# A graph-attention layer and a graph-sum layer: projecting the nodes by W0 before the attention sum instead of after it

## The chip, the core and the metric

The kernel runs on one NeuronCore of one Trainium2 chip. Its engines work side by side and meet at semaphores: TensorE (PE in the profile; PEld is its weight load), VectorE (DVE), ScalarE (ACT), GpSimdE (POOL) and SyncE (SP, which here only starts transfers). The metric is the device time of one execution in microseconds (us). The kernel before took 392.75 us (median of 3 runs, 392.48 to 392.75).

## The reference

4096 nodes with 128 features, and a 4096 x 4096 adjacency of 0 and 1. Two layers, each behind a layer norm and a relu, each added to x:

```python
h = jnp.maximum(_layernorm(x, axis=-1), 0.0)
x = x + _L0_gnn_ref(h, adj, L0_gnn_W, L0_gnn_a)      # attention
h = jnp.maximum(_layernorm(x, axis=-1), 0.0)
x = x + _L1_gnn_ref(adj, h, adj, L1_gnn_W, L1_gnn_b) # relu((adj @ h) @ W1 + b1)

# inside the attention layer
h = x @ W.T
s_i = h @ a1
s_j = h @ a2
e = jax.nn.leaky_relu(s_i[:, None] + s_j[None, :], negative_slope=0.2)
att = jnp.where(adj > 0, e, jnp.asarray(NEG_INF, dtype=e.dtype))
h_prime = jax.nn.softmax(att, axis=1) @ h
```

The exponential of a leaky relu splits into two products: where s_i + s_j > 0 the weight of neighbour j for node i is E_i F_j, elsewhere it is another pair of factors. So the sum over neighbours is one 0/1 matrix product for the positive neighbours and one for the others, each scaled per node afterwards. The softmax's denominator is one more column of the same products. Since the sum is linear, W can be applied to the summed rows or to the neighbours' rows; the kernel before does the first.

## The kernel before, in words

The nodes are cut into 32 tiles of 128 (NJ). The attention's target nodes are taken in 8 groups of 512 (NG), each of 4 blocks of 128 (NB); the neighbours are summed in 8 chunks of 4 tiles (NCH). A chunk of a group is 16 pairs of a block and a neighbour tile.

**Opening.** SP loads x, DVE takes the statistics, POOL the deviations (rs), ACT writes the centred and relu'd rows (hc). PE turns the first three groups of 512 nodes (`turn_x`, L825, 128 x 128 transposes) and multiplies them by two columns made of W0 and a (`cols`, L831), which gives the scores of the first 12 tiles; DVE makes the scores of the other 20 by row products (L515). The scores go through PE once to become a row (`first_row`, L837), which ACT copies to `s_row` (L423). The largest score is spread over all partitions by one product of ones (L860), and with it the factors F, and G = F times rs, are made.

**X.** ACT writes the upper half of hc times G as fp16 into XA and XB (`high_of_f`, L418), DVE the rest (`low_of_f`, L584): 258 columns per neighbour tile, with the denominator's column.

**Masks.** ACT (3 of 4 tiles, L382) and DVE (1 of 4, L574) write a key per pair, and DVE ands it with the adjacency M: `pos` (L618) and `neg` (L625). Both are kept for two chunks, so `pos` of a chunk waits until PE is done with the chunk two earlier.

**Sums on PE** (`chunk`). In group 0 a pair costs one product of 258 columns (L884) and two of 129 (L890, L892), all in the bank acc[b]. In groups 1 to 7 blocks 0 to 2 put the second mask's sum into a bank of their own, aux[b], with one product of 258 columns (L887); block 3 keeps the two of 129, because aux[3] is in use for the group ends. Between group 0's chunks PE also sums hc times rs over 22 tiles (`sum_hn`, L810; 13 of them before the first chunk); DVE adds the other 10 (L595), and PE spreads that sum (L934). It serves nodes without neighbours.

**Group end.** For every block ACT scales the sums out of the banks (L389, L392), DVE adds the lower halves (L636, L642, L647). DVE joins the two parts (L654) and makes 1/denominator. PE then turns the group's 512 rows (`turn`, L919, after chunk 1 of the next group), ACT copies them to uT (L397), PE multiplies them by W0 transposed (`project`, L925, after chunk 2), and DVE adds the result to x (L670, after chunk 4), from which the second layer's rows h2 are made (ACT L402 and L407, DVE L691).

**Second layer.** After group 7 PE runs `aggregate` (L969): 640 products of h2 with the adjacency, in rounds, with the projection by W1 (L952) and the stores behind. The turning and projection of group 7 stand inside round 0.

The order on each engine is the order of the code; nothing plans it. The matrix products that work on fp32 (L810, L816, L825, L831, L837, L919, L925, L952) appear in the trace as two products each, except the transposes, which appear once.

Of the kernel before, what the change touches and what calls it, by code (L numbers as in the profile page):

```python
# [34 lines left out]
ALU = mybir.AluOpType  # L35
# [26 lines left out]
SC = 4096.0  # L62
EPS = 1e-5
# [31 lines left out]
def gat_sum_kernel(nc, x_in, adj_in, w0_in, w0t_in, a_in, w1_in, b1_in, out, s_dram):  # L95
    with ExitStack() as ctx:
# [40 lines left out]
        hsum = sb("hsum", [P, F], F32)  # L137
# [11 lines left out]
        v = sb("v", [P, PAIRED * W], F32)  # L149
# [22 lines left out]
        def sems(names):  # L172
# [5 lines left out]
        w_here, w0_here, a_here = sems("w_here w0_here a_here")  # L178
# [7 lines left out]
        ht_turned, ht_by_act, ht_by_dve, cols_summed, scores_made = sems(  # L186
            "ht_turned ht_by_act ht_by_dve cols_summed scores_made")
# [13 lines left out]
        hsum_steps, lone_summed, lone_made = sems("hsum_steps lone_summed lone_made")  # L201
# [9 lines left out]
        dve_epi, u_whole, u_turned, ut_here, att_made, x1_made, var_made, pool_epi, devs_made = sems(  # L211
            "dve_epi u_whole u_turned ut_here att_made x1_made var_made pool_epi devs_made")
# [8 lines left out]
        gmv3 = gmv[:, :].rearrange("p (j k) -> p j k", k=2)  # L221

# [12 lines left out]
        def _(sp):  # L235
# [4 lines left out]
            sp.dma_start(w0t[:, :], w0t_in).then_inc(w_here, 16)  # L240
# [20 lines left out]
        def _(pool):  # L261
# [65 lines left out]
            p.tensor_scalar(rsc[:, :], rs[:, :], SC, 0.0, ALU.mult, ALU.add).then_inc(rsc_made, 1)  # L327
# [27 lines left out]
        def _(act):  # L355
# [5 lines left out]
            for q in range(XQ):  # L361
# [10 lines left out]
                if q == 2:  # L372
                    act.wait_ge(si_turned, 1)
                    a(s_turned[0:NB, :], aux[0][0:NB, 0:P], ACT.Copy).then_inc(s_turned_made, 1)
# [12 lines left out]
            def high_part(g, b):  # L387
# [35 lines left out]
            a(s_row[:, 0:IG], aux[0][:, :], ACT.Copy).then_inc(row_made, 1)  # L423
# [3 lines left out]
            keys(0, 1, end=2)  # L427
            act.wait_ge(less_max, 1)
# [3 lines left out]
            for k, X in enumerate((XA, XB)):  # L432
                a(X[:, :, 0, F], Fs[:, k * NJ:(k + 1) * NJ], ACT.Copy, scale=SC).then_inc(f_high, 1)
            act.wait_ge(g_made, 1)
            high_of_f(0)
            high_of_f(1)
            keys(0, 1, first=2)
            for c in range(NCH - 1):
                high_of_f(2 * c + 2)
                high_of_f(2 * c + 3)  # L440
                if c:
# [7 lines left out]
            def group(g):  # L449
# [4 lines left out]
                for c in range(2, NCH):  # L454
                    keys(g, c)
                    if c == 4:
                        turned(g - 1)
# [13 lines left out]
            turned(NG - 1)  # L471
# [10 lines left out]
        def _(dve):  # L482
# [38 lines left out]
            def turned_x(g):  # L521
                dve.wait_ge(ht_turned, g + 1)
                dv.tensor_copy(hT[:, g * IG:(g + 1) * IG], acc[g][:, :]).then_inc(ht_by_dve, 1)

            cols = aux[1][:, 0:2 * NT * NB].rearrange("p (j k) -> p j k", k=2)
# [53 lines left out]
            def low_of_f(m):  # L579
                c, k = divmod(m, 2)  # L580
                X = (XA, XB)[k]
                dve.wait_ge(xab_high, m + 1)
                for j in range(c * NB, (c + 1) * NB):
                    last = dv.scalar_tensor_tensor(X[:, j, 1, 0:F], hc[:, j * F:(j + 1) * F],  # L584
# [3 lines left out]

            def node_sum(c):
                for k in range(BESIDE[c]):  # L590
                    m = sum(BESIDE[:c]) + k
                    j = SUMS[-1] + m
                    if m:
                        dve.wait_ge(hsum_steps, m)
                        dv.scalar_tensor_tensor(hsum[:, :], hc[:, j * F:(j + 1) * F], rs[:, j:j + 1], hsum[:, :],  # L595
                                                ALU.mult, ALU.add).then_inc(hsum_steps, 1)
                    else:
                        dv.tensor_scalar(hsum[:, :], hc[:, j * F:(j + 1) * F], rs[:, j:j + 1], None,
                                         ALU.mult).then_inc(hsum_steps, 1)
# [32 lines left out]
            def gather(g, blocks, paired=True):  # L632
# [5 lines left out]
                for b in blocks:  # L638
                    if paired and b < PAIRED:
                        vb = v[:, b * W:(b + 1) * W]  # L640
                        dve.wait_ge(v_high, g * PAIRED + (b + 1 - PAIRED))
# [23 lines left out]
            def residual(g):  # L665
                dve.wait_ge(att_made, g + 1)
                dve.wait_ge(dve_epi, g * EPI + 2)
                for b in range(NB):
                    xb = x[:, ds(g * IG + b * F, F)]
                    last = dv.scalar_tensor_tensor(xb, aux[3][:, b * F:(b + 1) * F], rv[:, b:b + 1], xb,  # L670
# [42 lines left out]
            for k, X in enumerate((XA, XB)):  # L713
                last = dv.scalar_tensor_tensor(X[:, :, 1, F], Fs[:, k * NJ:(k + 1) * NJ], SC, X[:, :, 0, F],
# [5 lines left out]
            for c in range(NCH - 1):  # L720
                keys(0, c + 1, c + 1)
                low_of_f(2 * c + 2)
                node_sum(c + 1)
                split_pos(0, c + 1, c + 1)
                low_of_f(2 * c + 3)
                split_neg(0, c + 1, c + 1)
# [3 lines left out]
            def group(g, late=False):  # L730
# [8 lines left out]
                if not paired:  # L739
                    dve.wait_ge(lone_summed, 1)  # L740
# [288 lines left out]
```

## Time and profile before

| what | value |
|---|---|
| median of 3 runs | 392.75 us |
| the profiled execution, its own time | 392.65 us |
| its span, first to last instruction | 390.8 us |
| PE busy / DVE busy / ACT busy | 97% / 59% / 51% |
| first chunk's first product | 25.24 us |
| group 1's first product | 59.60 us |
| first product of the second layer | 267.97 us |

The 1.9 us between span and time lie around the profiled instructions. A busy row of PE contains products that overlap: each is listed with some 0.27 us, but they start every 0.11 us, so starts of rows are what to compare. "Idle before" in brackets at the end of a timeline row is what the engine waited for.

### The profile page before, as it was taken

To read this page: it belongs to the slowest core of one execution; us is meant where nothing else is said; L and a number is where in the kernel's file an instruction comes from. 1 tells how busy PE (TensorE), PEld (TensorE's weight loads), DVE (VectorE), ACT (ScalarE), POOL (GpSimd) and SP (SyncE) were. 2 spreads that over 40 slices of the span, in tenths; PEclk is the share of its full clock that TensorE was granted. 3 is DMA by queue.
4 is the path that set the end of the run, shared out by engine and by line. 5 is a ranking of instruction groups with operands and counts; after the bars stand their busy time and mean duration, and the time that the engine had idled before them with its cause. 6 is when DMAs were issued, how large, how long until landed. Compare 5 with 4: busy or idle time off the path is not lost.

```text
span 390.8 us, 8519 instructions
## 1 busy us (share of the span) xinstructions
PE 378.0 (97%) x3299; PEld 300.3 (77%) x3299; DVE 228.8 (59%) x744; ACT 199.5 (51%) x434; POOL 73.2 (19%) x137
## 2 busy tenths in 40 slices
PE   3998999999999999999999999999999999999996
PEld 2987899989989988988988988986545554554596
DVE  5989999888768768768768768764210310110112
ACT  4999987576596586686686686642200000000010
POOL 3951220151240140101221130010432000000000
PEclk9999999999999999999999999999999999999999
DMA  7699999729999399105688674000199991000000
GB/s 242 59 106 140 108 108 108 81 72 146 107 107 107 30 88 107 20 0 52 56 80 73 62 70 37 0 0 0 14 107 106 124 125 40 27 27 2 27 29 29
DMA packets 15327, 27.57 MB, mean 71 GB/s; under 512 B 1992, under 2 KB 2888, under 8 KB 15176
## 3 DMA queue, kind: packets, MB, share of 16 engines
q0 software_dynamic: 11520, 20.98, 55.3%
q1 hardware_dynamic: 3496, 6.24, 4.8%
q8 instruction: 12, 0.20, 0.2%
q10 hardware_dynamic: 288, 0.07, 0.1%
q14 instruction: 11, 0.09, 0.1%
HBM read 88.08 MB, written 2.11 MB: 231 GB/s over the span
## 4 chain that ended last, share of the span: by engine, by line
PE 91%; DVE 7%; DMA 1%; ACT 1%; issue 0%; SPq 0%; DVEq 0%
PE aux L969 28%; PE acc L884 28%; PE aux L887 19%; PE acc L892 5%; PE acc L890 4%; DVE XAB L584 2%; PE acc L952 2%; PE aux L925 2%; DMA x<-x_dram 1%; DVE M L515 1%; PE aux L919 1%; DVE neg L625 1%; DVE st L499 1%; PE acc L825 1%; DVE pos L618 1%
## 5 line engine op out<-in xcount | busy, mean ns | idle before, releaser
L884 PE MATMUL acc<-XAB,pos 128*128 128x258 f16 x1008 | 225.1, 273 | 2.2 <-DVE neg L625 2.2
L887 PE MATMUL aux<-XAB,neg 128*128 128x258 f16 x672 | 151.0, 272 | 0.0
L382 ACT ACTIVATE key<-s_row,bsj 128x512 fp8e4<-128x512 f32 x192 | 123.6, 710 | 32.9 <-DVE neg L625 32.8
L884 PEld LDWEIGHTS acc<-XAB,pos 128*128 128x128 fp8e4 x1008 | 98.4, 98 | 11.9 <-DVE neg L625 2.7
L969 PE MATMUL aux<-M,h 128*128 128x512 fp8e4 x384 | 84.2, 379 | 0.0
L892 PE MATMUL acc<-XAB,neg 128*128 128x129 f16 x336 | 74.9, 223 | 0.0
L890 PE MATMUL acc<-XAB,neg 128*128 128x129 f16 x336 | 73.7, 219 | 0.0
L887 PEld LDWEIGHTS aux<-XAB,neg 128*128 128x128 fp8e4 x672 | 65.4, 97 | 8.0
L969 PEld LDWEIGHTS aux<-M,h 128*128 128x128 f16 x384 | 37.5, 98 | 43.5
L618 DVE TENSOR_TENSOR pos<-M,key 128x512 uint32<-128x512 uint32 x64 | 44.2, 691 | 38.3 <-PE acc L892 27.9
L791 DVE TENSOR_TENSOR tt<-acc,b 128x128 f32<-128x128 f32 x32 | 7.3, 284 | 90.6 <-PE acc L952 90.6
L478 ACT ACTIVATE uT<-aux 128x512 f32<-128x512 f32 (+2 forms) x10 | 5.1, 512 | 99.4 <-PE aux L969 92.1
L283 POOL DMA_DIRECT2D M<-adj_dram x64 | 35.7, 568 | 68.3 <-DVE neg L625 42.6
L625 DVE TENSOR_TENSOR neg<-M,pos 128x512 uint32<-128x512 uint32 x64 | 44.2, 691 | 1.9
L892 PEld LDWEIGHTS acc<-XAB,neg 128*128 128x128 fp8e4 x336 | 32.7, 97 | 4.3
L890 PEld LDWEIGHTS acc<-XAB,neg 128*128 128x128 fp8e4 x336 | 32.4, 96 | 0.8
L574 DVE TENSOR_SCALAR key<-s_row,nsj 128x512 uint8 (+1 forms) x64 | 29.8, 475 | 0.0
L969 PE MATMUL aux<-XAB,h 128*128 128x128 fp8e4 (+2 forms) x256 | 28.8, 272 | 0.0
L294 POOL TENSOR_SCALAR gve<-gmv 128x4 f32<-128x4 f32 x8 | 2.4, 297 | 132.8 <-DVE gmv L685 132.8
L969 PEld LDWEIGHTS aux<-XAB,h 128*128 128x128 f16 x256 | 19.9, 98 | 8.3
L402 ACT ACTIVATE tt<-x,gnm 128x128 f32<-128x128 f32 x32 | 10.2, 390 | 28.8 <-POOL grs L297 28.8
L389 ACT ACTIVATE u<-acc,Es 128x129 f32<-128x129 f32 x32 | 11.7, 368 | 16.8 <-PE aux L887 13.8
(103 smaller groups left out, 307.2 us busy)
## 6 DMA issues: line engine op xcount, KB each, us to landing
M<-adj_dram POOLq DMA_DIRECT2D x64, 256.0 KB, 12.0
XAB<-adj_dram POOLq DMA_DIRECT2D x16, 256.0 KB, 18.9
x<-x_dram SPq DMA_DIRECT2D x8, 256.0 KB, 4.5
out_dram<-x SPq DMA_DIRECT2D x7, 256.0 KB, 2.3
s_row<-s_dram SPq DMA_DIRECT2D x1, 1280.0 KB, 7.1
s_row<-s_dram SPq DMA_DIRECT2D x1, 512.0 KB, 8.7
out_dram<-x SPq DMA_DIRECT2D x1, 128.0 KB, 1.7
out_dram<-x SPq DMA_DIRECT2D x2, 64.0 KB, 1.8
```

The costliest lines, as they stand in the source:

```text
L283: pool.dma_start(to[:, c * CH:(c + 1) * CH].bitcast(F8), adj_in[g * P:(g + 1) * P, c * CH:(c + 1) * CH]).then_inc(adj_here[c], 16)
L382: last = a(key[:, o + k * IG:o + (k + 1) * IG].bitcast(F8), s_row[:, g * IG:(g + 1) * IG], ACT.Relu, bias=bsj[:, j:j + 1], scale=BIG, satu ...
L389: a(u[:, b * W:(b + 1) * W], acc[b][:, 0:W], ACT.Copy, scale=Es[:, ds(g * NB + b, 1)]).then_inc(u_high, 1)
L402: last = a(tt[:, b * F:(b + 1) * F], x[:, ds(g * IG + b * F, F)], ACT.Relu, bias=gnm[:, b:b + 1], scale=SC)
L574: last = dv.tensor_scalar(key[:, o + k * IG:o + (k + 1) * IG], s_row[:, ds(g * IG, IG)], nsj[:, j:j + 1], float(KEY), ALU.is_gt, ALU.mult)
L618: dv.tensor_tensor(pos[:, o:o + CH].bitcast(U32), m, key[:, o:o + CH].bitcast(U32), ALU.bitwise_and).then_inc(pos_made, 1)
L625: dv.tensor_tensor(neg[:, o:o + CH].bitcast(U32), m, pos[:, o:o + CH].bitcast(U32), ALU.bitwise_xor).then_inc(neg_made, 1)
L884: mm(acc[b][:, 0:2 * W], dp, XA[:, j, :, :].rearrange("p k w -> p (k w)"), start=first, stop=end, skip_group_check=True)
L887: last = mm(aux[b][:, 0:2 * W], dn, XB[:, j, :, :].rearrange("p k w -> p (k w)"), start=first, stop=end, skip_group_check=True)
L890: mm(acc[b][:, 2 * W:3 * W], dn, XB[:, j, 0, :], start=False, stop=False, skip_group_check=True)
L892: last = mm(acc[b][:, 2 * W:3 * W], dn, XB[:, j, 1, :], start=False, stop=end, skip_group_check=True)
L969: last = mm(aux[r % 4][:, 0:nb * P], h2[:, (2 * j + k) * F:(2 * j + k + 1) * F], src[:, j * IG + b0 * P:j * IG + (b0 + nb) * P].bitcast(F8 ...
```

## The change

W0 is applied to the nodes before the attention sum. In the opening and during group 0 each group of 512 rows of hc is turned (`turn_x`, now for all 8 groups), copied by ACT or DVE to a buffer of three groups (hT), and multiplied by W0 transposed (`project_x`). ACT and DVE make X from that product in its bank; only group 0's is copied to uT first. The turning, the copy to uT and the projection at the group ends go, in all 8 groups. aux[3] is free thereby, and block 3 uses two banks as the others do. The node sum is now made wholly on PE, before the first chunk, as 32 products that give it already turned (`sum_nodes`); one product projects it (`lone`). The scale that keeps X in fp16's range is 512 instead of 4096 (FC). Before anything else PE multiplies ones by ones 14 times (WARM) into a bank that nothing reads.

```diff
-SUMS = (2, 13, 15, 17, 19, 20, 21, 22, 22)
-BESIDE = (0, 0, 3, 3, 1, 1, 1, 1)
+SUMS = (8, 16, NJ)
-PAIRED = NB - 1
+AHEAD = 3
+WARM = 14
...
+        def turned_bank(g):
+            return acc[g] if g < AHEAD else aux[0 if g == AHEAD else 3]
+        def projected_bank(g):
+            return aux[g % AHEAD]
+        def projected_tile(j):
+            c, b = divmod(j, NB)
+            return (projected_bank(c) if c else uT)[:, b * F:(b + 1) * F]
...
-                if g and b < PAIRED:
+                if g:
                     a(v[:, b * W:(b + 1) * W], aux[b][:, 0:W], ACT.Copy,
...
-            def turned(g):
-                act.wait_ge(u_turned, g + 1)
-                a(uT[:, :], aux[3][:, :], ACT.Copy).then_inc(ut_here, 1)
...
             def high_of_f(m):
                 c, k = divmod(m, 2)
+                act.wait_ge(projected, c + 1)
                 for j in range(c * NB, (c + 1) * NB):
-                    last = a((XA, XB)[k][:, j, 0, 0:F], hc[:, j * F:(j + 1) * F], ACT.Copy,
+                    last = a((XA, XB)[k][:, j, 0, 0:F], projected_tile(j), ACT.Copy,
...
+            a(uT[:, :], projected_bank(0)[:, :], ACT.Copy).then_inc(first_here, 1)
             act.wait_ge(less_max, 1)
...
-                dve.wait_ge(xab_high, m + 1)
+                dve.wait_ge(xab_high, 2 * c + 2 if c else m + 1)
...
-                    dv.tensor_tensor(u[:, 0:PAIRED * W], u[:, 0:PAIRED * W], v[:, :], ALU.add).then_inc(u_joined, 1)
+                    dv.tensor_tensor(u[:, :], u[:, :], v[:, :], ALU.add).then_inc(u_joined, 1)
...
+            dve.wait_ge(nodes_summed, 1)
+            dv.tensor_copy(sumT[:, :], aux[3][:, 0:P]).then_inc(sum_here, 1)
...
+            for c in range(2, NCH):
+                keys(0, c, c)
+                low_of_f(2 * c)
+                low_of_f(2 * c + 1)
+                if c + 2 < NG:
+                    turned_x(c + 2)
+                split(0, c, c, False)
...
+            pe.wait_ge(consts, 2)
+            for _ in range(WARM):
+                mm(aux[1][:, 0:P], ones[:, :], ones[:, :], start=True, stop=True, skip_group_check=True)
...
+            def project_x(g):
+                if g > AHEAD:
+                    pe.wait_ge(xab_made, 2 * (g - AHEAD) + 2)
+                for b in range(NB):
+                    at = g % AHEAD * IG + b * P
+                    last = mm(projected_bank(g)[:, b * F:(b + 1) * F], hT[:, at:at + P], w0t[:, :],
+                              start=True, stop=True, skip_group_check=True)
+                last.then_inc(projected, 1)
...
-                        if not isinstance(t, int) and b < PAIRED:
+                        if not isinstance(t, int):
...
             first_chunk()
+            turn_x(AHEAD + 1)
+            pe.wait_ge(ht_by_act, 2)
+            project_x(AHEAD)
             for c in range(1, NCH):
                 chunk(0, c, c)
-                sum_hn(SUMS[c], SUMS[c + 1])
...
+                if c + AHEAD + 1 < NG:
+                    turn_x(c + AHEAD + 1)
+                if c + AHEAD < NG:
+                    pe.wait_ge(ht_by_dve, c + 2)
+                    project_x(c + AHEAD)
...
                     chunk(g, c, g * NCH + c)
-                    if c == 1:
-                        turn(g - 1)
-                    if c == 2:
-                        project(g - 1)
...
-                    if r == 0 and j == 7:
-                        turn(NG - 1)
-                    if r == 0 and j == 15:
-                        project(NG - 1)
```

PE's opening before, from its first product to group 0's first chunk (M is the space that holds hc and hT, L810 the node sum, L860 the spread of the largest score, L903 the first chunk):

```order
L816 MATMUL aux<-w,uT 128x128 x2
L818 MATMUL aux<-a,w 128x2
L825 MATMUL acc<-ident,M 128x128 x8
L831 MATMUL aux<-wa,M 128x2 x4
L825 MATMUL acc<-ident,M 128x128 x4
L849 MATMUL aux<-ident,s_cols 4x128
L831 MATMUL aux<-wa,M 128x2 x4
L837 MATMUL aux<-s_turned,ident 128x128 x4
L831 MATMUL aux<-wa,M 128x2 x4
L810 MATMUL aux<-M,rs 128x128 x2
L860 MATMUL aux<-tt,ones 128x128
L810 MATMUL aux<-M,rs 128x128 x11
```

And the same stretch now, from the second two-column product of the scores (L863) on; L821 is the node sum, L869 the row, L856 the projection, L847 the transposes, L898 the spread, L943 the first chunk:

```order
L863 MATMUL aux<-wa,M 128x2 x4
L821 MATMUL aux<-rs,M 128x128 x8
L869 MATMUL acc<-s_turned,ident 128x128 x4
L856 MATMUL aux<-w0t,M 128x128 x4
L863 MATMUL aux<-wa,M 128x2 x4
L821 MATMUL aux<-rs,M 128x128 x8
L898 MATMUL aux<-tt,ones 128x128
L821 MATMUL aux<-rs,M 128x128 x16
L847 MATMUL aux<-ident,M 128x128 x4
L856 MATMUL aux<-w0t,M 128x128 x4
L943 MATMUL acc<-XAB,pos 128x258 x16
```

Eight products of the node sum now stand between the second scores and the row that ACT waits for, one projection behind the row, eight more products ahead of the spread that DVE waits for, and sixteen, a turning and a projection between the spread and the first chunk. Ahead of these rows one more projection (of group 0) stands between the first scores and the third turning.

DVE in group 0 before, around its third chunk:

```order
L574 TENSOR_SCALAR key<-s_row,nsj 128x512
L584 SCALAR_TENSOR_TENSOR XAB<-M,Gs,XAB 128x128 x4
L598 TENSOR_SCALAR hsum<-M,rs 128x128
L595 SCALAR_TENSOR_TENSOR hsum<-M,rs,hsum 128x128 x2
L618 TENSOR_TENSOR pos<-M,key 128x512
L584 SCALAR_TENSOR_TENSOR XAB<-M,Gs,XAB 128x128 x4
L625 TENSOR_TENSOR neg<-M,pos 128x512
```

and now, for the same chunk (L602 is `low_of_f`, which reads the projected rows in their bank, L541 the copy of turned rows to hT):

```order
L592 TENSOR_SCALAR key<-s_row,nsj 128x512
L602 SCALAR_TENSOR_TENSOR XAB<-aux,Gs,XAB 128x128 x8
L541 COPY M<-aux 128x512
L624 TENSOR_TENSOR pos<-M,key 128x512
L631 TENSOR_TENSOR neg<-M,pos 128x512
```

DVE's part of the node sum has gone, a copy of 512 columns has come, and both halves of X stand ahead of both masks.

## Rows read from the trace of the kernel before

**Rows 1.** The page's chain that ended last, by engine

```profile
PE 91%; DVE 7%; DMA 1%; ACT 1%; issue 0%; SPq 0%; DVEq 0%
```

**Rows 2.** Chain in order of time: start us, us, what

```profile
100.61 0.95 PE aux L925 x8
...
271.58 0.44 PE aux L919 x4
...
275.47 0.89 PE aux L925 x8
```

**Rows 3.** Timeline of PE, group 1: start us, us, engine, line, operation

```profile
59.60 0.27 PE L884 MATMUL acc<-XAB,pos 128*128 128x258 f16 x1
...
62.24 0.27 PE L884 MATMUL acc<-XAB,pos 128*128 128x258 f16 x1
...
63.15 0.27 PE L884 MATMUL acc<-XAB,pos 128*128 128x258 f16 x1
```

**Rows 4.** Timeline of DVE, group 3, around its second and third chunk

```profile
122.06 0.55 DVE L654 TENSOR_TENSOR u<-u,v 128x387 f32<-128x387 f32 x1
...
125.51 0.69 DVE L625 TENSOR_TENSOR neg<-M,pos 128x512 uint32<-128x512 uint32 x1
```

**Rows 5.** Timeline of PE at the same place

```profile
126.23 0.60 PE L919 MATMUL aux<-ident,u 128*128 128x128 f32 x4
```

**Rows 6.** Waits: engine, line, waited for: us in total, times, longest us

```profile
DVE pos L618 <- PE acc L892: 27.9, 24, 2.2
```

**Rows 7.** Groups by line, shapes apart: busy us, mean ns, idle before

```profile
L636 DVE SCALAR_TENSOR_TENSOR u<-acc,Es,u 128x129 f32<-128x129 f32 x32 | 11.2, 351 | 10.6 <-ACT u L389 10.5
...
L584 DVE SCALAR_TENSOR_TENSOR XAB<-M,Gs,XAB 128x128 f16<-128x128 f32 x64 | 18.2, 349 | 0.4 <-ACT XAB L418 0.4
...
L791 DVE TENSOR_TENSOR tt<-acc,b 128x128 f32<-128x128 f32 x32 | 7.3, 284 | 90.6 <-PE acc L952 90.6
```

**Rows 8.** Timeline of PE, opening and start of group 0

```profile
10.24 1.77 PE L831 MATMUL aux<-wa,M 128*128 128x2 f32 x8
11.87 1.09 PE L825 MATMUL acc<-ident,M 128*128 128x128 f32 x4
...
20.38 0.80 PE L860 MATMUL aux<-tt,ones 128*128 128x128 f32 x2 [0.55 <-DVE tt L566]
20.97 3.41 PE L810 MATMUL aux<-M,rs 128*128 128x128 f32 x15
...
25.24 1.95 PE L903 MATMUL acc<-XAB,pos 128*128 128x258 f16 x16
```

**Rows 9.** PE's weight loads by line, 21 to 24.4 us

```profile
L810 PEld LDWEIGHTS aux<-M,rs 128*128 128x128 f32 x18 | 4.0, 333 | 0.0
```

**Rows 10.** The same, 43.5 to 43.9 us

```profile
L810 PEld LDWEIGHTS aux<-M,rs 128*128 128x128 f32 x4 | 0.5, 191 | 0.0
```

**Rows 11.** Timeline of DVE, opening and start of group 0

```profile
14.21 0.66 DVE L523 COPY M<-acc 128x512 f32<-128x512 f32 x1
14.79 0.17 DVE L532 TENSOR_TENSOR s_cols<-aux,rs 128x8 f32<-128x8 f32 x1
...
26.58 0.48 DVE L574 TENSOR_SCALAR key<-s_row,nsj 128x512 uint8<-128x512 f32 x1
26.98 1.14 DVE L584 SCALAR_TENSOR_TENSOR XAB<-M,Gs,XAB 128x128 f16<-128x128 f32 x4
28.03 0.68 DVE L618 TENSOR_TENSOR pos<-M,key 128x512 uint32<-128x512 uint32 x1
```

**Rows 12.** Timeline of ACT, the same stretch

```profile
17.39 0.57 ACT L423 ACTIVATE s_row<-aux 128x512 f32<-128x512 f32 x1
18.00 3.17 ACT L382 ACTIVATE key<-s_row,bsj 128x512 fp8e4<-128x512 f32 x5
...
22.56 2.45 ACT L418 ACTIVATE XAB<-M,Gs 128x128 f16<-128x128 f32 x8
```

**Rows 13.** Stretches of one us at the end: us, PE busy, PEclk, DMA

```profile
390.00:390.80 0.80, 0.00 (x0) 0.50 0.00 0
```

More of the change, by code:

```diff
@@ L422, in _ @@
             act.wait_ge(row_summed, 1)
[L423 removed]
+            a(s_row[:, 0:IG], acc[3][:, :], ACT.Copy).then_inc(row_made, 1)
             act.wait_ge(row_made, 1)
@@ L440, in _ @@
                 high_of_f(2 * c + 3)
+                if c == 0:
+                    act.wait_ge(ht_turned, AHEAD + 1)
+                    act.wait_ge(projected, 1)
+                    a(hT[:, 0:IG], turned_bank(AHEAD)[:, :], ACT.Copy).then_inc(ht_by_act, 1)
                 if c:
@@ L587, in low_of_f @@
                 last.then_inc(xab_made, 1)
[L589 to L599, printed above, removed]
             def late_scores(k):
@@ L719, in _ @@
             low_of_f(1)
[L720 to L726, printed above, removed]
+            dve.wait_ge(nodes_summed, 1)
+            dv.tensor_copy(sumT[:, :], aux[3][:, 0:P]).then_inc(sum_here, 1)
+            keys(0, 1, 1)
+            split(0, 1, 1, False)
+            low_of_f(2)
+            low_of_f(3)
+            for c in range(2, NCH):
[5 more added lines that the diff above has]
+                split(0, c, c, False)
+            dve.wait_ge(lone_summed, 1)
+            dv.tensor_copy(lone[:, 0:F], aux[3][:, 0:F]).then_inc(lone_made, 1)
             dve.wait_ge(row_here, 16)
@@ L822, in turn_x @@
                 pe.wait_ge(hc_made, g + 1)
+                if g == AHEAD:
+                    pe.wait_ge(first_here, 1)
+                elif g == AHEAD + 1:
+                    pe.wait_ge(sum_here, 1)
+                elif g > AHEAD:
+                    pe.wait_ge(ht_by_dve, g - AHEAD + 1)
                 for b in range(NB):
                     j = g * NB + b
-                    last = nc.tensor.transpose(acc[g][:, b * P:(b + 1) * P], hc[:, j * F:(j + 1) * F], ident[:, :])
+                    last = nc.tensor.transpose(turned_bank(g)[:, b * P:(b + 1) * P], hc[:, j * F:(j + 1) * F],
+                                               ident[:, :])
                 last.then_inc(ht_turned, 1)
+            def project_x(g):
+                if g > AHEAD:
+                    pe.wait_ge(xab_made, 2 * (g - AHEAD) + 2)
[4 more added lines that the diff above has]
+                last.then_inc(projected, 1)
             def cols(g):
@@ L914, in first_chunk @@
                     last.then_inc(block_summed, 1)
-            def turn(g):
-                pe.wait_ge(u_whole, g + 1)
-                for b in range(NB):
-                    last = nc.tensor.transpose(aux[3][:, b * P:(b + 1) * P], u[:, b * W:b * W + F], ident[:, :])
-                last.then_inc(u_turned, 1)
-            def project(g):
-                pe.wait_ge(ut_here, g + 1)
-                for b in range(NB):
-                    last = mm(aux[3][:, b * F:(b + 1) * F], uT[:, b * P:(b + 1) * P], w0t[:, :],
-                              start=True, stop=True, skip_group_check=True)
-                last.then_inc(att_made, 1)
             first_chunk()
+            turn_x(AHEAD + 1)
+            pe.wait_ge(ht_by_act, 2)
+            project_x(AHEAD)
             for c in range(1, NCH):
                 chunk(0, c, c)
-                sum_hn(SUMS[c], SUMS[c + 1])
-            pe.wait_ge(hsum_steps, sum(BESIDE))
-            mm(aux[3][:, 0:F], ones[:, :], hsum[:, :], start=False, stop=True,
-               skip_group_check=True).then_inc(lone_summed, 1)
-            pe.wait_ge(w_here, 48)
+                if c + AHEAD + 1 < NG:
[3 more added lines that the diff above has]
+                    project_x(c + AHEAD)
+                if c == NG - AHEAD:
+                    pe.wait_ge(ht_by_dve, NG - 2)
+                    mm(aux[3][:, 0:F], sumT[:, :], w0t[:, :], start=True, stop=True,
+                       skip_group_check=True).then_inc(lone_summed, 1)
+            pe.wait_ge(w_here, 32)
+            pe.wait_ge(lone_made, 1)
             with pe.Fori(1, NG) as g:
```

81 lines of the change are left out of this document (45 added, 36 removed).

## The prediction

> **What bounds the kernel now.** I read the chain of waits by engine first: PE holds 91% of it [rows 1]. In order of time it lies on DVE and ACT up to group 0's third chunk and on PE from there to the end, so the kernel has two stretches with different rules. In the groups and in the second layer every instruction that leaves PE shortens the time, as long as DVE's masks still come early enough. In the opening PE is not the bound, and work put on it costs nothing until somebody waits for it. The timelines of PE, DVE and ACT over the first 45 us show who waits there. PE runs slowly there: 18 weight loads of the node sum take 333 ns each between 21 and 24.4 us, the same loads 191 ns later [rows 9, 10]. The page's granted clock reads full all along, but the rows say it was at the lower of the two levels (1.2 of 2.4 GHz) to 24.4 us at least and at the upper when the first chunk starts at 25.24; I put the rise at 24.8. At that level a pass of 128 columns in fp32 starts every 0.213 us (fifteen in 3.41 us, the last one's 0.42 taken off); an fp32 product is two of them, 0.427 us. Four transposes take 0.85, four two-column products 1.7 [rows 8].
>
> **What goes in groups 1 to 7 and behind.** Turning costs PE 0.44 us, in the second layer as in the loop, projecting 0.95 in the loop and 0.89 in the second layer [rows 2]: 7 x 1.39 + 1.33 = 11.06 us, all on the chain. Block 3 in two banks: 12 pairs with two 258-column products take 59.60 to 62.24, so 0.220 each; four with one of 258 and two of 129 take 0.91, so 0.2275 each [rows 3]. 7 groups x 32 pairs x 0.0075 = 1.7 us. ACT loses a copy of 512 columns per group and gets one of 129; its wait for masks covers that.
>
> What is late next is DVE's mask for the third chunk. In group 3 it ends at 125.51 + 0.69 = 126.20, and PE, which comes out of the second chunk at 126.23, still turns for 0.44 [rows 4, 5]. Without the turning, and 0.06 sooner by two faster chunks, PE stands there at 126.17. The mask comes later than before: the join grows from 387 columns (0.55 us) to 516; one of 128 columns takes 0.284 [rows 4, 7], so about 1.04 ns a column and 0.13 us more. With 0.05 from signal to start PE waits (126.20 + 0.13 + 0.05) - 126.17 = 0.2 us. Groups 2 to 4 repeat the row within 0.02; in 5 to 7 the mask ends 0.2 sooner and the wait is about 0.05. Sum 0.8 us; nothing if the join costs nothing more, 1.9 if block 3's second part comes through ACT one copy (0.27) later and all of that shows in seven groups. I take 0.8, from the row itself. In the other chunks DVE waits for PE, 24 times and 27.9 us in all [rows 6], and keeps a margin.
> Net of this part: -11.06 - 1.7 + 0.8 = -12.0 us.
>
> **Group 0.** Before, from the first chunk's product (25.24) to group 1's (59.60) it takes 34.4 us [rows 3, 8], with DVE as the bound first. After: per chunk DVE has a key 0.40, eight lower halves 2.1, a copy 0.58, two masks 1.25, so 4.3 us [rows 11]; ACT eight upper halves 2.35 and three keys of 0.61, 4.2 us [rows 12]; PE 16 x 0.2275 + 0.44 + 0.95 = 5.0 us. So PE is the bound, with 0.7 us to DVE. That X is now read from a bank costs nothing on DVE: L636 reads one and takes 351 ns for 129 columns, L584 does not and takes 349 for 128 [rows 7]. Sum on PE: 8 chunks x 3.64, four turnings 1.76, five projections 4.75, one product 0.24 = 35.9, so +1.5 us. If DVE were the bound in these five chunks (0.7 us more each), +3.5 further; if the projections hid completely, -4.9.
>
> **The opening.** Added on PE: 14 products of ones, projections of groups 0, 1 and 2, the turning of group 3, 32 products of the node sum for 13. The ones run from about 1.0, when they are made, and are over by 1.0 + 14 x 0.427 = 7.0 at the latest; PE's first product stood at 6.8 before. They cost at most 0.2 us, and will bring the clock up somewhere between 4 and 7. The question is whether it is still up at 10 us. Between 7.5 and 10 PE has eight transposes and otherwise waits for hc, wa and hT; in the kernel's last 0.8 us, soon after its last product, the granted clock is at 0.50 [rows 13]. So I take it as fallen by 10. The Trainium skill (TensorE: Matmul & The Clock Gate, section What's actually happening) calls the low rate the default, which activity lifts and idling brings back; by it the ones gain nothing behind 10 us. The last row agrees that it falls soon.
>
> At the lower level PE then goes: scores of group 0 10.14 to 11.85, projection 13.56, turning 14.41, the small transpose 14.63, second scores 16.33. DVE, which read those at 14.79 [rows 11], gets them at 16.6, +1.8. Eight products of the node sum follow, to 19.75, then the row. In the trace the clock rose 4.4 us into the run of products without a gap that began at 20.38 with the spread [rows 8]; the first such run now begins at 16.33, so I let it rise at 20.7. The row ends at 21.1, ACT copies it at 21.3 instead of 17.39 and has its five keys at 25.0 instead of 21.17 [rows 12]; the copy to uT (0.5) behind them is hidden by what follows. PE: projection 22.05, third scores 22.9. DVE's maximum is ready about 1 us behind them, but eight products of the node sum hold PE until 24.8; spread 25.05, and DVE and ACT need 0.8 until the factors are begun at 25.9. The first half of X is ready 3.1 later, 29.0: four upper halves of 0.29 and four lower ones of 0.26 [rows 11, 12], and 0.8 for the factors. PE meanwhile: sixteen products 28.85, turning 29.3, projection 30.25. So the first chunk starts at 30.25, +5.0 us, and PE is what comes last; DVE's X for the second chunk (34.6) is ready before PE asks at 35.25.
>
> **Sum.** 392.65 (the profiled execution's own time: span 390.8 and 1.85 around it; 0.1 below the median of 392.75) - 12.0 + 1.5 + 5.0 = 387.15, say **387.2 us**.
>
> **Rivals.**
> *The clock stays up from the ones on.* Then every pass costs 0.12 instead of 0.213: scores done at 11.0, projection 11.95, second scores 13.4, node sum 15.3, row 16.2 (ACT isn't free for it before 17.39), second sum 20.0 just behind DVE's maximum, last sum 24.2, first chunk at 25.6, +0.4. Time 382.6. For it: in the groups PE never falls. Against it: the sparse stretch before 10, and rows 13.
> *The clock rises late.* If it doesn't rise in that first run, everything to the second eight products runs slowly: row 21.5, third scores 24.9, sum 28.3; it rises at 29.3, last sum 32.8, first chunk 34.2, +9.0. Time 391.1.
> *Slower: the opening becomes PE's and runs slowly to the end.* From 10.14 PE's instructions up to the first chunk are 131 passes of 0.213, 28.0 us, so that starts at 38.1, +12.9: time 395.0. This needs a clock that stays low through 24 products in a row; it turns the sign from a first chunk later than 25.24 + 10.5 = 35.7. Against it: the 4.4 us above.
> *The loop doesn't give what leaves it.* If DVE's chain behind a group's last block sets the pace, each of groups 2 to 7 waits some 0.8 us instead of 0.2 or less; 4 us come back, 391.2. For it: the small margin of the third chunk; against it: the 27.9 us that DVE waits for PE [rows 6].
>
> **How the numbers follow.** The forecast 0.50 (its own range 385 to 389, by the rise some us sooner or later and 0 to 1.9 for the join); clock up 0.22; late rise 0.13; slow opening 0.08; loop 0.07. The range 382 to 391.5 leaves out the slow opening and a little on either side. A measurement tells 0.2% (0.8 us) from no change: the forecast, the clock up and two thirds of the late rise and of the loop are faster, 0.85; the rest of the late rise and of the loop the same, 0.07; the slow opening 0.08.
>
> **What would show it.** Weight loads of the projections at 333 ns from 10 to 20 us and at 191 later, and DVE's second scores at 16.6; the first chunk at 30.25; group 0 35.9 us long with no wait of PE between chunks; groups of 28.2 to 28.4 us (128 pairs of 0.220 and the wait) with PE idle 0.2 us ahead of the third chunk; the second layer 1.33 shorter. The prediction is wrong if loads at 191 ns stand in the first scores (then 382.6), if the first chunk comes behind 35.7, or if PE waits in more than one chunk of a group.

## The result, and the profile after

The changed kernel takes 383.26 us (median of four, 382.81 to 384.31), the kernel before beside it 392.75: a ratio of 0.9761, with a 95% interval of 0.975 to 0.9773. That is 9.5 us less, where 5.5 were predicted. The profiled execution is the longest of the four: 384.31 us with a span of 382.5; the other spans are 381.0 to 381.5. Its mean granted clock is 0.996, theirs 1.000, and that will matter. (A stretch ahead of the first change on record counts as full in this mean: the profiled execution of the kernel before, slow to 24.8 us, has 0.999.)

Engines, clock slices, the chain and two groups, from the page of the kernel after:

```profile
PE 376.0 (98%) x3111; PEld 294.7 (77%) x3111; DVE 230.5 (60%) x739; ACT 196.9 (51%) x435; POOL 73.8 (19%) x137
PEclk9899999999999999999999999999999999999999
PE 96%; DMA 1%; ACT 1%; DVE 1%; issue 0%; SPq 0%; POOL 0%
L924 PE MATMUL acc<-XAB,pos 128*128 128x258 f16 x1008 | 223.3, 273 | 0.1
L927 PE MATMUL aux<-XAB,neg 128*128 128x258 f16 x896 | 197.7, 272 | 0.0
```

PE holds 96% of the chain (91% before [rows 1]): the opening, which was DVE's and ScalarE's, is now PE's too. One slice of the granted clock shows 8. The windows of PE over the opening of the same kernel (stretch, its length, PE busy and instructions, granted clock, DMA share, GB/s) place it:

```profile
4.20:10.90 6.70, 4.37 (x35) 1.00 0.75 267
11.00:14.30 3.30, 3.30 (x17) 0.50 0.50 43
14.40:27.00 12.60, 12.60 (x111) 1.00 1.02 97
```

The timeline of PE in the opening (start, length, line, tiles, count, and the wait before it), to hold against [rows 8]:

```profile
1.02 4.87 PE L828 MATMUL aux<-ones 128*128 128x128 f32 x28 [1.02 <-POOL lone L279]
...
10.34 1.26 PE L863 MATMUL aux<-wa,M 128*128 128x2 f32 x8 [0.18 <-ACT M L385]
11.46 2.06 PE L856 MATMUL aux<-w0t,M 128*128 128x128 f32 x8
...
14.37 0.96 PE L863 MATMUL aux<-wa,M 128*128 128x2 f32 x8
15.19 2.03 PE L821 MATMUL aux<-rs,M 128*128 128x128 f32 x16
...
21.91 0.39 PE L898 MATMUL aux<-tt,ones 128*128 128x128 f32 x2
22.14 3.74 PE L821 MATMUL aux<-rs,M 128*128 128x128 f32 x32
...
27.04 0.72 PE L943 MATMUL acc<-XAB,pos 128*128 128x258 f16 x5
```

The clock came up under the ones at 4.1 us, fell to the lower level at 10.97 and came back at 14.38; from there it stays up to the end. The first chunk's products (L943) start at 27.04, 1.8 us later than before (25.24). PE works without a wait from the first scores at 10.34 to there; DVE's second scores, held back by the slow stretch, are read at 15.37 instead of 14.79 [rows 11].

DVE at the third chunk of group 3, PE beside it, and the first product of the second layer, from the timelines of the same kernel:

```profile
122.38 0.69 DVE L660 TENSOR_TENSOR u<-u,v 128x516 f32<-128x516 f32 x1
...
125.97 0.69 DVE L631 TENSOR_TENSOR neg<-M,pos 128x512 uint32<-128x512 uint32 x1
```

```profile
126.51 0.27 PE L927 MATMUL aux<-XAB,neg 128*128 128x258 f16 x1
126.80 0.27 PE L924 MATMUL acc<-XAB,pos 128*128 128x258 f16 x1
...
261.04 7.28 PE L1001 MATMUL aux<-M,h 128*128 128x512 fp8e4 x33
```

Turning and projecting are gone from the groups. The second part of the chunk's masks ends at 126.66, where it ended at 126.20 before [rows 4], and PE's step between the last product of the second chunk and the first of the third is 0.29 us instead of 0.11: the predicted wait, 0.18 us where 0.2 was said.

Where the time went, by the two profiled executions: the first chunk starts 1.8 later; from there to group 1 it takes 35.7 instead of 34.4, +1.4; groups 1 to 7 take 198.3 (62.77 to 261.04) instead of 208.4, -10.1; the second layer 121.5 instead of 122.8, -1.3. Sum -8.3 (before rounding), the difference of the two spans (390.8 and 382.5).

### The profile page after: what moved, and what is told of

Its sections match the earlier page's. It is cut to its first block, busy times and chain, and to the rows that moved or that the text cites. A ratio compares the mean times of both kernels' runs of the same rounds, so it can differ in the third digit from the quotient of the medians.

```text
span 382.5 us, 8150 instructions
## 1 busy us (share of the span) xinstructions
PE 376.0 (98%) x3111; PEld 294.7 (77%) x3111; DVE 230.5 (60%) x739; ACT 196.9 (51%) x435; POOL 73.8 (19%) x137
## 4 chain that ended last, share of the span: by engine, by line
PE 96%; DMA 1%; ACT 1%; DVE 1%; issue 0%; SPq 0%; POOL 0%
PE acc L924 29%; PE aux L1001 29%; PE aux L927 26%; PE aux L856 2%; PE acc L984 2%; PE aux L821 2%; PE acc L932 2%; PE acc L930 2%; DMA x<-x_dram 1%; PE aux L863 1%; ACT M L378 1%; PE aux L847 1%; PE acc L952 0%; PE acc L943 0%; PE acc L869 0%; DVE st L514 0%
## 5 line engine op out<-in xcount | busy, mean ns | idle before, releaser
L927 PE MATMUL aux<-XAB,neg 128*128 128x258 f16 x896 | 197.7, 272 | 0.0
L927 PEld LDWEIGHTS aux<-XAB,neg 128*128 128x128 fp8e4 x896 | 87.1, 97 | 11.4
L297 POOL DMA_DIRECT2D M<-adj_dram x64 | 34.9, 557 | 65.2 <-DVE neg L631 39.3
L412 ACT ACTIVATE tt<-x,gnm 128x128 f32<-128x128 f32 x32 | 10.2, 390 | 28.9 <-POOL grs L311 28.9
L932 PE MATMUL acc<-XAB,neg 128*128 128x129 f16 x112 | 25.0, 223 | 0.0
L930 PE MATMUL acc<-XAB,neg 128*128 128x129 f16 x112 | 24.6, 220 | 0.0
L642 DVE SCALAR_TENSOR_TENSOR u<-acc,Es,u 128x129 f32<-128x129 f32 x32 | 11.2, 351 | 9.9 <-ACT u L403 9.5
L429 ACT ACTIVATE XAB<-aux,Gs 128x128 f16<-128x128 f32 x56 | 15.3, 400 | 2.8 <-PE aux L856 2.8
## 6 DMA issues: line engine op xcount, KB each, us to landing
XAB<-adj_dram POOLq DMA_DIRECT2D x16, 256.0 KB, 19.1
```

What stands on the lines that cost most here:

```text
L297: pool.dma_start(to[:, c * CH:(c + 1) * CH].bitcast(F8), adj_in[g * P:(g + 1) * P, c * CH:(c + 1) * CH]).then_inc(adj_here[c], 16)
L429: last = a((XA, XB)[k][:, j, 0, 0:F], projected_tile(j), ACT.Copy, scale=Gs[:, k * NJ + j:k * NJ + j + 1])
L927: last = mm(aux[b][:, 0:2 * W], dn, XB[:, j, :, :].rearrange("p k w -> p (k w)"), start=first, stop=end, skip_group_check=True)
L930: mm(acc[b][:, 2 * W:3 * W], dn, XB[:, j, 0, :], start=False, stop=False, skip_group_check=True)
L932: last = mm(acc[b][:, 2 * W:3 * W], dn, XB[:, j, 1, :], start=False, stop=end, skip_group_check=True)
```

## The experiments

The theory after the result: groups, second layer and group 0 did what the prediction said, and what it missed is the clock in the opening. Rivals: the opening got cheap for another reason (the added work was hidden), or the gain lies in a term that was mis-sized.

**Without ones, twice.**

```diff
-WARM = 14
+WARM = 0
```

> The changed kernel without its fourteen products of ones. Theory A (the clock rises because PE works without a gap from the first scores on, from 10.34 us; what ran before the gaps of 6 to 10 us is forgotten): the granted clock is at the lower level up to about 14.4 us as in the changed kernel's profile, the scores and the first projection that there still ran at the upper one to 10.97 cost 0.3 us more, the first chunk's products start at 27.0 to 27.6, time 383.5 to 384.8. Rival B (the ones brought the clock's second rise forward): the rise is late, as the prediction had it (20.7) or later, the first chunk starts at 29 to 31, time 386 to 388.5.

Measured: 383.07, 384.98, 388.89 and 392.41 us, median 386.93, a ratio of 0.9857 (0.9796 to 0.9917). The first lies below theory A's range, the second just above it, the last two beyond theory B's: the executions scatter by 9.3 us, which neither theory had. The profile is that of the shortest execution, so the kernel was run once more for a trace:

> The kernel without ones once more, for another execution's trace: its four executions lay between 383.07 and 392.41 us, and the one in the profile was the shortest. Theory A (without ones the moment at which the clock rises differs from execution to execution, and the opening with it): the weight loads turn from 333 to 191 ns at another moment than the 10.6 us of the first profile, and the first chunk starts later or sooner by about half of the difference; the groups take 28.2 to 28.4 us as ever. Rival B (something else than the clock differs): loads turn at 10.6 again and the time is lost in the groups or in the second layer.

Measured: 388.40 us. The weight loads of the second scores, eight of them in each trace, first without ones, then without ones again, with the start of the first chunk on PE:

```profile
12.77 0.97 PEld L863 LDWEIGHTS aux<-wa,M 128*128 128x128 f32 x8
```

```profile
25.53 1.95 PE L943 MATMUL acc<-XAB,pos 128*128 128x258 f16 x16
```

```profile
14.47 1.83 PEld L863 LDWEIGHTS aux<-wa,M 128*128 128x128 f32 x8
...
21.66 0.97 PEld L863 LDWEIGHTS aux<-wa,M 128*128 128x128 f32 x8
```

```profile
31.21 1.95 PE L943 MATMUL acc<-XAB,pos 128*128 128x258 f16 x16
```

It is one program, and the same eight loads take 0.97 us in one execution and 1.83 in the other. In the first the loads turn short at 10.6 us and stay short. In the second they are long to 19.4 us, and the windows of PE show a second fall right behind:

```profile
19.40:22.70 3.30, 3.30 (x28) 1.00 1.01 100
22.80:26.10 3.30, 3.30 (x17) 0.50 1.05 109
26.20:31.00 4.80, 4.80 (x45) 1.00 1.07 107
```

The first chunk starts at 25.5 in one and at 31.2 in the other, 5.7 us apart, and the times differ by 5.3; groups 1 to 7 take 198.2 us in both (61.6 to 259.8, 66.9 to 265.1), and group 0 takes 0.3 less in the second. So the difference between these two executions is the opening's clock, its late rise and its second fall. The two at 388.89 and 392.41 have no trace: that the clock is their cause as well is likely, but not shown. The stretch up to 19.4 reads 1.00 in the view although its loads are long, since the granted clock has no record before its first change there; long loads are the sign to go by.

**Four ones.** WARM = 4.

> The changed kernel with four products of ones instead of fourteen: about 1.7 us of work, over by 3 us. Theory A (the ones have to run up to W0's products for the clock to be up there): like no ones, executions that differ by several us, between 383 and 392. Rival B (any early work is enough): 382.6 to 384.4 in all, as with fourteen.

Measured: 384.31 to 388.35, median 385.43, and in the profile (388.35) long loads to 19.1 us again, the second fall at 22.6 and the first chunk at 31.0. That is theory A: in this trace four ones do what none do. Between the changed kernel's fourteen and none lie 3.7 us in the median, and a spread of 1.5 us against one of 9.3, four executions each. Fourteen don't rule a slow execution out: the last kernel below (e13_best_gaps) has fourteen too, and one of its six takes 387.15, at a mean clock of 0.987.

**The ones alone, in the kernel before.**

```diff
+            pe.wait_ge(consts, 2)
+            for _ in range(WARM):
+                mm(aux[1][:, 0:P], ones[:, :], ones[:, :], start=True, stop=True, skip_group_check=True)
             pe.wait_ge(a_spread, 2)
```

> The kernel before with the fourteen ones alone, nothing else changed. Theory A (PE is not what comes last in the old opening, so a faster PE there gives little): first chunk at 24.9 to 25.3 instead of 25.24, time 392.3 to 392.9. Rival B (the slow node sum up to 24.4 us held the first chunk): weight loads of the node sum at 191 ns instead of 333, first chunk 0.8 to 1.5 sooner, time 391.2 to 392.0.

Measured: 391.84 us against 392.59, ratio 0.9985 (0.9974 to 0.9995): 0.7 us, a time within theory B's range. The windows of PE:

```profile
4.70:11.40 6.70, 4.51 (x35) 1.00 0.67 241
11.50:25.00 13.50, 12.66 (x56) 0.50 0.89 82
25.20:40.00 14.80, 13.03 (x162) 1.00 1.06 130
```

The clock comes up at 4.7, is down at 11.5 and stays down to 25.1; the mean granted clock is 0.983 to 0.987 in all ten executions. The old opening does not keep what the ones give: from 11.5 to 19 us it has five transposes, eight two-column products and the row, with a wait of 0.82 us among them, where the new one has projections and node sum as well. The ones bring the clock up in both kernels; it is then down for 13.7 us in the old opening, in the new one for 3.4 or not at all. That the denser work is what brings it back is argued from this, not shown by a run of its own. The first chunk starts at 25.19 there (25.24 before), which is theory A's; of the 0.5 us between the two profiled spans, 0.4 lie in group 0, and why is open. The kernel before can do the same without ones: beside these experiments 4 of its 40 executions have a mean clock of 0.986 and take 391.63 to 392.03, the other 36 take 392.19 to 393.59. So what the ones add there may be no more than that each execution is of the first kind.

**Ones in the gaps too.** Five more ahead of the first wait, three behind W0's products, two between the first two turnings and one behind them.

> The changed kernel with ones in PE's gaps as well: five more ahead of the first wait, three behind W0's products, two between the first two turnings, one behind them. Theory A (the gaps let the clock fall at 10.97): no fall, the row of the granted clock full from 4 us on, first chunk at 25.7 to 26.2 instead of 27.04, DVE's second scores near 14.4; time 382.7 to 383.3, since three of the four executions of the changed kernel show a full clock and have 0.06 to 0.5 us less than the median of all or lie at it. Rival B (the fall does not hang on the gaps): the clock still falls near 11 us, first chunk at 27.0 to 27.3, time 384.0 to 384.6.

Measured: 382.74 (382.61 to 382.98), and no fall in the trace, as theory A has it; the first chunk starts at 25.0, sooner than its 25.7 to 26.2. A window of PE:

```profile
11.00:25.00 14.00, 14.00 (x123) 1.00 0.91 83
```

Two other kernels with this same order of PE speak against it, though: the one with three banks has two executions of four, and the last but one below (e12_best) two of five, at a mean clock of 0.996 and 0.6 to 1.7 us above their others; when the clock fell in these is not on record. With gaps left open it is one of four (the changed kernel), one of four (late lone products, below) and three of six (the last one below, e13_best_gaps). So filling the gaps doesn't decide whether the clock falls. What does is open.

And nineteen ones can cost more than fourteen. PE in the opening of e12_best, where the loads turned short only at 7.2 us, and then of the kernel with the gaps filled, where it was 4.2:

```profile
3.74 4.74 PE L834 MATMUL aux<-ones 128*128 128x128 f32 x26
8.31 0.61 PE L838 MATMUL aux<-w,uT 128*128 128x128 f32 x4
...
26.19 1.95 PE L955 MATMUL acc<-XAB,pos 128*128 128x258 f16 x16
```

```profile
3.74 3.28 PE L828 MATMUL aux<-ones 128*128 128x128 f32 x26
6.86 0.61 PE L832 MATMUL aux<-w,uT 128*128 128x128 f32 x4
...
25.01 1.95 PE L949 MATMUL acc<-XAB,pos 128*128 128x258 f16 x16
```

W0's products wait for the ones to 8.31, and the first chunk starts 1.2 us later. Fourteen would be over by 7.0 even at the lower level, at the 0.427 us each of the prediction.

**Block 3 in one bank again,** in the kernel with the gaps filled. The conditions `if g` and `not isinstance(t, int)` get back their `b < PAIRED` with three blocks, and v and the join are 387 columns wide.

> The kernel with the gaps filled by ones (382.74 us), with block 3 of a group back in one bank, as it was before the change: two products of 129 columns in place of one of 258, the join over 387 columns again. Theory A (the term of the prediction: 0.0075 us a pair, 32 pairs in each of seven groups, all of it on PE): chunks of 3.55 to 3.60 us instead of 3.52, 1.7 us more, less the 0.1 to 0.7 us of waits for the third and sixth chunks' masks that a shorter join and a slower PE take away; time 383.8 to 384.5. Rival B (the pairs of one bank run as fast as those of two): 382.0 to 382.8.

Measured: 384.37 (383.57 to 385.07). Two windows of PE, groups 2 and 5:

```profile
90.12:118.59 28.47, 28.47 (x291) 1.00 1.05 118
175.54:203.91 28.37, 28.37 (x291) 1.00 0.74 68
```

A group without waits takes 28.37 us (groups 5 to 7) instead of 28.19 (late lone products, next), so the four pairs of a chunk in one bank cost 0.02, 0.18 us a group and 1.3 in seven, where the prediction had 1.7. Of it 0.9 remains in the trace (199.1 us for groups 1 to 7 against 198.2), since the waits for masks fall to nothing in groups 5 to 7 and to 0.1 in 2 to 4.

**The lone products late.**

```diff
                     split(g, c, t + c, late)
+                    if c == 2:
+                        whole(g - 1)
```

where `whole` holds the four products with `lone` and the reciprocal, taken out of `complete`.

> The changed kernel with the four lone products and the reciprocal of a group's end moved on DVE from ahead of the third chunk's masks to behind them; the join stays. Theory A (the third chunk waits for its masks, which these 1.4 us hold up): the chunk before it takes 3.52 us in every group instead of 3.78, 3.68 and 3.62, and nothing takes its place, since the fourth chunk's masks are ready 1.6 us early: 3 x 0.26 + 2 x 0.16 + 0.1 = 1.2 us gone, time 381.8 to 382.3. Rival B (the masks of the fourth or of the sixth chunk, or the residual behind them, become late instead): 383.0 to 383.5, with PE idle ahead of a later chunk.

Measured: 382.79 (382.15 to 383.88). Three windows of PE, groups 1, 2 and 3:

```profile
60.99:89.62 28.63, 28.30 (x259) 1.00 0.63 82
89.62:117.80 28.18, 28.18 (x258) 1.00 1.05 120
117.80:145.99 28.19, 28.19 (x258) 1.00 0.86 85
```

Groups 2 to 4 took 28.37 in the changed kernel, 5 and 6 took 28.26 and 7 took 28.21, so the wait for the third chunk's masks cost 3 x 0.18 + 2 x 0.08 + 0.03 = 0.73 us. My 1.2 had read 0.08 too much at each chunk: from the last product of one chunk to that of the next it is 3.70, 3.60 and 3.54, not 3.78, 3.68 and 3.62. Group 1 gives 0.23 of it back: there the late scores of the second layer hold up the sixth chunk (4.01 instead of 3.78), as theory B said. The median lies between the two theories' ranges. This execution has the opening of the changed kernel with the clock up throughout: its first chunk starts at 24.96.

**A part of the node sum early.** On top of the filled gaps, four of its products between the first two turnings.

> The kernel with the gaps filled (382.74 us; first chunk at 24.9 us), with the first four products of the node sum moved from behind the second scores to PE's gap between the first two turnings, where two products of ones stood. PE gets 0.8 us less work ahead of the first chunk. Theory A (with the clock up, DVE's X is nearly as late as PE: X's first half was ready at 24.5, and PE waited 0.34 us for X of the second chunk): the first chunk starts 0.4 to 0.6 sooner, the wait ahead of the second chunk grows by as much, time 382.3 to 382.8. Rival B (the opening is PE's alone): group 1 starts 0.8 sooner, time 381.8 to 382.1.

Measured: 382.94 (382.87 to 383.62), no gain, above both theories' ranges. The first chunk starts at 25.13, 0.1 later than with the gaps filled alone: the node sum now stands ahead of the second turning, the scores start 0.6 us later (0.25 of it because W0's products do), and the 0.8 that PE saves are spent. DVE's X is last by 0.44 us ahead of the second chunk, 0.34 without it.

**The factors early.** On top of that, the spread of the maximum ahead of the node sum's second eight products, and ScalarE's copy behind its exponentials.

> The kernel before this one in the list, with the spread of the maximum ahead of the second eight products of the node sum, and ScalarE's copy of the projected first group behind its exponentials instead of ahead of them. Theory A (DVE and ScalarE set the first chunk by now): the factors are ready 0.4 to 0.5 us sooner and X with them; first chunk and group 1 0.4 to 0.5 sooner than in the kernel before, time 381.8 to 382.4. Rival B (PE sets it): no difference, within 0.2 us.

Measured: 386.21 (385.55 to 387.15), 3.3 us longer, which neither theory had. The windows of PE, then its timeline from the row on:

```profile
7.30:17.40 10.10, 10.10 (x90) 1.00 0.67 110
17.50:24.20 6.70, 5.81 (x29) 0.50 0.95 90
```

```profile
14.78 1.14 PE L821 MATMUL aux<-rs,M 128*128 128x128 f32 x8
15.85 1.15 PE L871 MATMUL acc<-s_turned,ident 4*128 4x128 f32 x8
16.93 1.63 PE L858 MATMUL aux<-w0t,M 128*128 128x128 f32 x8
18.35 1.71 PE L865 MATMUL aux<-wa,M 128*128 128x2 f32 x8
20.95 0.80 PE L900 MATMUL aux<-tt,ones 128*128 128x128 f32 x2 [0.89 <-DVE tt L584]
...
29.53 0.72 PE L947 MATMUL acc<-XAB,pos 128*128 128x258 f16 x5
```

The clock falls at 17.4 and comes back at 24.3; all four executions have a mean of 0.990 to 0.994. The earlier place had nothing to give: in the kernel before this one the spread starts at 19.91, right behind DVE's maximum (19.52 + 0.33). The node sum's products, which look like filler in PE's way, were what PE did while it waited for the maximum; now it waits 0.89 us, and these products come behind. W0's products also start 1.2 us later than there, behind the ones. What brings the clock down is open: up to 17.4 PE's order is that of the kernel before this one, whose four executions have a mean of 0.999 to 1.000.

**All of it,** with the late scores beside chunks 2, 3, 5 and 6:

> All of it: gaps filled, four products of the node sum early, factors early, the lone products and the reciprocal behind the third chunk's masks, and the second layer's late scores in group 1 beside chunks 2, 3, 5 and 6 instead of 2 to 5. Theory A: 0.73 us from the waits of groups 2 to 7, 0.2 to 0.25 from group 1, on top of the opening's: every group 28.2 us long, time 380.9 to 381.5. Rival B (a wait comes up elsewhere, as ahead of the sixth chunk of group 1 in the kernel with late lone products): 381.8 to 382.5.

Measured: 386.85 (386.33 to 387.01), outside both theories. The clock falls at 19.3, here behind 0.9 us in which PE waits for the maximum, and comes back at 26.2. Groups 2 to 7 take 28.18 and 28.19, so the late lone products pay there as before; group 1 waits 0.65 ahead of its eighth chunk.

**The safe part of it,** with PE's order left alone, and once more without ones in the gaps:

> The kernel with the gaps filled (382.74 us), order of PE's opening untouched, with ScalarE's copy of the projected first group behind its exponentials, the lone products and the reciprocal behind the third chunk's masks, and the second layer's late scores in group 1 seven, seven and six beside chunks 2, 3 and 5. Theory A (the fall of the clock in the kernel with early factors came from PE's changed order, not from ScalarE's): no fall at 17 to 19 us, X 0.4 sooner and with it the 0.34 us wait ahead of the second chunk gone, 0.7 in groups 2 to 7, 0.2 to 0.3 in group 1; time 381.2 to 381.8. Rival B (the earlier factors bring the fall): clock lower from 17 to 24 us, time 385.5 to 386.5.

> The same without the ones in the gaps: fourteen ones as in the changed kernel. Theory A (gaps bring the fall near 11 us in some executions): one to three executions of five 0.9 to 1.5 us above the others, median 381.4 to 382.6. Rival B (ones in the gaps change nothing, the fall comes in some executions with or without them): both kernels the same within 0.3 us.

Measured: 383.44 (382.33 to 384.04) and 383.25 (382.14 to 387.15). No fall at 17 to 19 us in either trace, so ScalarE's order alone does not bring it; by the mean clock (0.990 to 0.994) it came in all nine executions with PE's new order, though in the first of the two traces ahead of the first product that had changed its place. With the gaps filled two of five executions have a lower mean clock, without three of six, so the ones in the gaps change nothing that these runs can tell: rival B. And the expected 1 to 1.5 us are not there. ScalarE in e12_best and, below, with the gaps filled alone:

```profile
22.72 0.66 ACT L446 ACTIVATE uT<-aux 128x512 f32<-128x512 f32 x1
23.46 2.45 ACT L429 ACTIVATE XAB<-uT,Gs 128x128 f16<-128x128 f32 x8
```

```profile
20.88 0.57 ACT L440 ACTIVATE uT<-aux 128x512 f32<-128x512 f32 x1
21.36 0.22 ACT L442 ACTIVATE Fs<-et 128x32 f32<-128x32 f32 x1
```

The copy stood in a place where ScalarE waited for DVE's maximum anyway; behind the exponentials it stands on the path to X, and PE waits 0.57 us ahead of the second chunk instead of 0.34. Groups 1 to 7 give 0.6 us. Seen over all their executions, no version here is faster than the changed kernel by more than these scatter.

## Why the prediction was right and where it was not

- **Groups 1 to 7 and the second layer: right but for the bank's size, -12.0 predicted, -11.4 measured.** Turning and projecting: a group went from 29.77 us to 28.37 with three banks and without waits, so 1.40 for the two, 1.39 predicted. The bank: 1.7 predicted, 1.3 measured. The join over 516 columns takes 0.69 us, 0.68 predicted. The wait ahead of the third chunk: 0.8 predicted, 0.73 measured. The second layer: 1.3 and 1.3. What was not foreseen is a wait of 0.26 us in group 1 ahead of its sixth chunk, where DVE also does the second layer's late scores; I had read groups 2 to 7 for margins, and group 1 only for its products.
- **Group 0: right.** 35.9 predicted, 35.7 measured, PE without a wait between its chunks. With the clock up it is 36.1, since X for the second chunk is then 0.34 us late. That X is read from a bank costs DVE nothing, as said: 344 ns for each of 56 pieces from a bank, 345 for each of 8 from uT.
- **The opening: the step that failed.** The term was +5.0; it measured +1.8 in the profiled execution, and -0.2 or -0.3 where the clock stays up (24.96 and 25.01 against 25.24). The steps ahead of it held in the main: the ones brought the clock up, it fell behind the sparse stretch (I said by 10 us, it was 10.97), and the projection's loads ran long. But the fall came late enough that the prediction's own sign of being wrong, loads at 191 ns in the first scores, stands in the trace (10.2 to 10.8 us):

```profile
L863 PEld LDWEIGHTS aux<-wa,M 128*128 128x128 f32 x5 | 0.6, 190 | 0.4 <-issue 0.4
```

What failed is the next one, "I let it rise at 20.7": it rose at 14.38. I took the rise as 4.4 us behind the start of a run without a gap, from the single rise in the trace, and let that run begin at 16.33, although by my own list PE has no gap from 10.14 on. From there the same 4.4 would have given 14.5, but that is luck and no rule. The trace it came from speaks against it, by two windows of PE in the kernel before, whose loads stay long up to 24 us:

```profile
8.25:14.60 6.35, 6.35 (x29) 1.00 0.45 66
14.90:19.80 4.90, 4.90 (x20) 1.00 0.88 76
```

So does the kernel without ones, where PE went without a gap from 10.05 to 19.4 before its loads turned short, and the clock fell again at 22.8 in the middle of a run. What sets the moment of the rise stays open.

- **The rival "the clock stays up from the ones on" is what three of four executions look like:** 382.6 predicted for it, 382.81 to 383.33 measured, with a mean clock of 1.000. None of the three has a trace, and a mean of 1.000 alone would not tell; the late lone products, with the same opening, have one with the clock up from 5.1 us on. I gave the rival 0.22. Against it I had set the sparse stretch and the clock's fall behind the kernel's last product [rows 13]. The Trainium skill (TensorE: Matmul & The Clock Gate, section What's actually happening) has the rule that idling brings the low rate back. That agrees with the trace of the changed kernel, where the clock fell behind waits; it does not agree with the fall at 22.8 us in a run without a wait.
- **And "the ones gain nothing behind 10 us" was wrong.** My forecast of the opening, slow to 20.7 us and the first chunk at 30.25, describes one of the two traced executions without them (19.4 and 31.2); in the other the loads turned short at 10.6. The same section of the Trainium skill says that the chip's look at PE runs freely and doesn't begin anew with the kernel. Two executions of one program with different moments of the rise agree with that; that it accounts for all of the 8.8 us between them is not shown.
- Sum, profiled execution: 387.15 - 3.2 (opening) - 0.1 (group 0) + 0.6 (groups and second layer) = 384.45, beside the 384.31 measured.

## What to carry to other kernels

Work that is moved off a bound engine's loop to its opening is priced by the clock that the engine has there, and one trace shows one execution's clock: look at weight loads of one form at several places, and give the clock's rise a range, not a time. What dummy products ahead of the first wait are worth differs with the work behind them (0.7 us in the old opening, 3.7 in the median in the denser one), and they have to end before the first real product at the lower level too. Before filler work is moved out of the way of a critical product, see whether that product's input is there any sooner, and what the engine would do in the filler's place: moving it cost 3.3 us, a wait and a fall of the clock together.

## What was not expected of the hardware

- One program, its executions 383.07 to 392.41 us. In the two traced ones without ones TensorE's clock rises at 10.6 and at 19.4 us, and in the second it falls once more for 3.4 us; that is worth 5.7 us at the first chunk.
- The clock falls in the middle of work: at 22.8 us without ones, at 17.4 with the factors early. In neither trace had PE waited in the stretch before (3.30 of 3.30 and 10.10 of 10.10 us busy).
